# Attention by 32 units of half a head instead of 16 heads, with even and odd key tiles summed apart

### What is the reference?

```python
x = L0_attn_x                                   # (1, 2048, 128)
h = layernorm(x) * (1 + ca) + sa
x = x + ga * _L0_attn_ref(h, ...)               # selective scan
h = layernorm(x) * (1 + cb) + sb
x = x + gb * _L0_ffn_ref(h, ...)                # 8 experts, 2 a token
...
# third step: softmax attention, 16 heads of 8 channels, 2048 tokens
q = _apply_rope((h @ Wq.T + bq).reshape(b, l, H, HD).transpose(0, 2, 1, 3), cos, sin)
k = _apply_rope((h @ Wk.T + bk).reshape(b, l, H, HD).transpose(0, 2, 1, 3), cos, sin)
v = (h @ Wv.T + bv).reshape(b, l, H, HD).transpose(0, 2, 1, 3)
scores = jnp.einsum('bhsd,bhed->bhse', q, k) * (1.0 / np.sqrt(HD))
attn = jax.nn.softmax(scores, axis=-1)
out = jnp.einsum('bhse,bhed->bhsd', attn, v).transpose(0, 2, 1, 3).reshape(b, l, e)
x = x + ga1 * (out @ Wo.T + bo)
...                                             # fourth step: 8 experts again
```

### What was edited?

The work is cut into 32 units of half a head (1024 queries). The maxima run one unit and 8 items ahead of the scores, in the same pairs beside each score item. The values matmuls handle two key tiles of one unit at a time: column groups 0 and 1 take the even tile for the two sets of 512 queries, groups 2 and 3 the odd tile. Even and odd tiles thus have outputs and sums of their own, which are stored apart and added on VectorE at the end of the attention. The output bank is copied once a unit (32 times, before 16), each copy is stored by 6 DMAs (before 5), and the one transposed row of a unit comes after its key tile 10 (before: after tiles 6 and 12 of a head). The probabilities' buffer keeps its size, as 8 half tiles. The wait constants and helpers that follow from this are left out below.

```diff
-STORES = NC + 1
+STORES = NC + 2
+UNITS = 2 * NH
+STEPS = KT // 2
+PROBS = 8
...
-SN = len(MAXIMA)
+SN = len(MAXIMA) // 2
 RING = 3
 DIRECT = 10
 LEAD = 8
-ROWS_AFTER = (6, 12)
+ROW_AFTER = 10
 ROWS = 2 * SHIFT * TPC
 ROW_LOADS = 16 * 2
-ENTRIES = 2 * KT + 2
-def entry(kt, hf, rows=True):
-    return 2 * kt + hf + (rows and sum(kt > after for after in ROWS_AFTER))
-ROW = [entry(after, 1) + 1 for after in ROWS_AFTER]
+def row_item(unit):
+    return 1 + (KT + 1) * (unit - 1) + ROW_AFTER + 1 if unit else 0
+def score_item(unit, kt):
+    return 1 + (KT + 1) * unit + kt + (kt > ROW_AFTER and unit + 1 < UNITS)
+ITEMS = score_item(UNITS - 1, KT - 1) + 1
...
-        sums = sb("sums", [128, SPAN])
+        sums = sb("sums", [128, 2, SPAN])
...
-        probs = attn_sb("probs", [128, 4, L])
+        probs = attn_sb("probs", [128, PROBS, HALF])
...
-        attnT = h0T
+        attnT = [h0T, normT]
...
+                def store(unit):
+                    h, hf, k = unit // 2, unit % 2, unit % 2
+                    sp.wait_ge(o_copied, unit + 1)
+                    if unit == 2 * (NH - UN):
+                        for b in range(2):
+                            sp.wait_ge(o_stored[b], 16 * STORES * (NH - UN))
+                        for a in range(2):
+                            sp.dma_start(sums[0:h * HD, a, :], sums_dram[a, 0:h].rearrange("h j t -> (h j t)").rearrange("(p t) -> p t", t=SPAN)).then_inc(o_in, 16)
+                            sp.dma_start(attnT[a][0:h * HD, :], o_dram[a, 0:h * HD].rearrange("r j t -> r (j t)")).then_inc(o_in, 16)
+                    for a in range(2):
+                        if h < NH - UN:
+                            sums_at = sums_dram[a, h, 2 * hf:2 * hf + 2, :]
+                        else:
+                            sums_at = sums[h * HD + 4 * hf:h * HD + 4 * hf + 4, a, :]
+                        sp.dma_start(sums_at, o_sb[HD + 64 * a:HD + 64 * a + 33:32, k, :]).then_inc(o_stored[k], 16)
+                        for side in range(2):
+                            c, at = 2 * hf + side, 64 * a + 32 * side
+                            if h < NH - UN:
+                                o_at = o_dram[a, h * HD:(h + 1) * HD, c, :]
+                            else:
+                                o_at = attnT[a][h * HD:(h + 1) * HD, c * C:(c + 1) * C]
+                            sp.dma_start(o_at, o_sb[at:at + HD, k, :]).then_inc(o_stored[k], 16)
...
+                    if u == 1:
+                        load_rows(0)
+                for unit in range(UNITS):
+                    h = unit // 2
+                    if unit:
+                        store(unit - 1)
+                    if unit + 1 < UNITS:
+                        load_rows(unit + 1)
+                    if unit % 2 and h + UN < NH:
+                        sp.wait_ge(s2_ps, score_item(unit, KT - 1) + 1)
                         load_q(sp, h + UN, h % UN)
                         load_k(sp, h + UN, h % UN)
-                store_head(NH - 1)
+                store(UNITS - 1)
...
+                def maxima(n):
+                    h, p = n // (2 * SN), n % (2 * SN)
+                    u = h % UN
                     qt, c, side = MAXIMA[p]
-                    if p == (DIRECT if hs == 0 else 0):
-                        pe.wait_ge(stack_in[u], turn * (16 * STACK_LOADS) + 16 * STACK_LOADS)
-                    bank = ring(hs, u, p)
-                    if hs == 0 and p < DIRECT:
+                    if n == DIRECT or (h and p == 0):
+                        pe.wait_ge(stack_in[u], (h // UN + 1) * (16 * STACK_LOADS))
+                    if n >= RING:
+                        pe.wait_ge(s1_read, n - RING + 1)
+                    bank = psum[:, 4 + n % RING, :]
+                    if n < DIRECT:
                         mm(bank, qkT[0][0:HD, qt * 128:(qt + 1) * 128], qkT[1][0:HD, c * C:(c + 1) * C],
                            start=True, stop=True).then_inc(s1_ps, 1)
                         return
                     mm(bank, q_stack[side_rows(side), u, 0, at:at + 128], k_stack[side_rows(side), u, c * C:(c + 1) * C],
                        start=True, stop=True).then_inc(s1_ps, 1)
...
-                def values(h, u, kt, rows):
-                    if kt == 0:
+                def values(unit, step):
+                    h = unit // 2
+                    if step == 0:
                         pe.wait_ge(v_head_ready, h + 1)
-                        pe.wait_ge(o_copied, h + 1)
-                    pe.wait_ge(p_ready, h * ENTRIES + (entry(kt, 1, rows) + 5))
-                    for j in range(NC):
-                        i = mm(psum[32 * j:32 * j + VM, 7, :], v_head[:, u, kt, :], probs[:, kt % 4, j * C:(j + 1) * C],
-                               start=kt == 0, stop=kt == KT - 1)
+                        if unit:
+                            pe.wait_ge(o_copied, unit)
+                    pe.wait_ge(p_ready, score_item(unit, 2 * step + 1) + 1)
+                    for a in range(2):
+                        kt = 2 * step + a
+                        for side in range(2):
+                            j = 2 * a + side
+                            i = mm(psum[32 * j:32 * j + VM, 7, :], v_head[:, h % UN, kt, :], probs[:, kt % PROBS, side * C:(side + 1) * C],
+                                   start=step == 0, stop=step == STEPS - 1)
                     i.then_inc(pv_done, 1)
-                def head(h, u, turn, following=NH):
-                    def ahead(e):
-                        d, q = (1, e + LEAD) if e + LEAD < 2 * KT else (2, e + LEAD - 2 * KT)
-                        if d > following:
-                            return [lambda: None] * 2
-                        return [lambda p=p: maxima(h + d, (u + d) % UN, p, turn + (u + d) // UN) for p in (2 * q, 2 * q + 1)]
+                def unit_work(unit):
+                    h, hf = unit // 2, unit % 2
                     for kt in range(KT):
-                        for hf in range(2):
-                            upper, lower = ahead(2 * kt + hf)
-                            upper()
-                            n = entry(kt, hf, following)
-                            if kt == 0:
-                                pe.wait_ge(rows_in[hf], h * ROW_LOADS + ROW_LOADS)
-                            pe.wait_ge(p_ready, h * ENTRIES + (n + 3))
-                            scores(u, kt, hf, n % 2, 0, 1)
-                            scores(u, kt, hf, n % 2, 0, 0)
-                            scores(u, kt, hf, n % 2, 1, 1)
-                            scores(u, kt, hf, n % 2, 1, 0).then_inc(s2_ps, 1)
-                            lower()
-                        if kt:
-                            values(h, u, kt - 1, following)
-                        elif h:
-                            values(h - 1, (u - 1) % UN, KT - 1, True)
-                        if following and kt in ROWS_AFTER:
-                            hf = ROWS_AFTER.index(kt)
-                            row(h + 1, hf, h * ENTRIES + (2 + ROW[hf]), ROW[hf] % 2)
-                for p in range(SN):
-                    maxima(0, 0, p)
-                for p in range(RING):
-                    maxima(1, 1, p)
+                        ahead = SN * (unit + 1) + 2 * (kt + LEAD)
+                        if ahead < SN * UNITS:
+                            maxima(ahead)
+                        if kt == 0:
+                            pe.wait_ge(rows_in[hf], h * ROW_LOADS + ROW_LOADS)
+                        n = score_item(unit, kt)
+                        pe.wait_ge(p_ready, n - 1)
+                        scores(unit, kt, 0, 1)
+                        scores(unit, kt, 0, 0)
+                        scores(unit, kt, 1, 1)
+                        scores(unit, kt, 1, 0).then_inc(s2_ps, 1)
+                        if ahead < SN * UNITS:
+                            maxima(ahead + 1)
+                        if kt % 2:
+                            if kt > 1:
+                                values(unit, kt // 2 - 1)
+                            elif unit:
+                                values(unit - 1, STEPS - 1)
+                        if kt == ROW_AFTER and unit + 1 < UNITS:
+                            row(unit + 1)
+                for n in range(SN + RING):
+                    maxima(n)
                 pe.wait_ge(v_all_ready, TILES)
-                for hf in range(2):
-                    row(0, hf, hf, hf)
-                for p in range(RING, 2 * LEAD):
-                    maxima(1, 1, p)
-                for h in range(NH):
-                    head(h, h % UN, h // UN, following=NH - 1 - h)
-                values(NH - 1, UN - 1, KT - 1, False)
+                row(0)
+                for n in range(SN + RING, SN + 2 * LEAD):
+                    maxima(n)
+                for unit in range(UNITS):
+                    unit_work(unit)
+                values(UNITS - 1, STEPS - 1)
...
+                def exponentials(unit, kt):
+                    n, key = score_item(unit, kt), KT * unit + kt
```

(222 more changed lines are left out.)

5 lines of the change are left out of this document (2 added, 3 removed).

### What does the profiler show before the change?

One profiled execution on the slowest core, in us unless ns is written; L12 is line 12 of the kernel. 1 busy time (PEld: TensorE's weight loads), 2 busy tenths in 40 slices (PEclk: granted clock), 3 DMA queues, 4 the chain that ended last, 5 costly groups with the idle time before them and its releaser, 6 DMA issues.

```text
span 1349.3 us, 20537 instructions
## 1 busy us (share of the span) xinstructions
PE 1165.4 (86%) x7616; PEld 566.3 (42%) x7616; DVE 956.5 (71%) x1563; ACT 736.8 (55%) x1054; POOL 313.8 (23%) x306
## 2 busy tenths in 40 slices
PE   7756776877876999999999999999999997858885
PEld 5422236777863223233333233333233321647775
DVE  2599975444038799999999999999999940451112
ACT  2743322344444027877877777877877786312122
POOL 0089840457526000000000000000000000106662
PEclk9979986887989559999999999999999998659898
DMA  2056502465651400111100010100011000035665
GB/s 94 8 181 208 188 0 77 126 188 181 197 166 54 134 13 2 30 30 30 30 26 7 29 31 30 30 27 7 29 30 30 4 3 3 1 97 184 217 215 174
DMA packets 59619, 104.88 MB, mean 78 GB/s; under 512 B 10256, under 2 KB 24336, under 8 KB 59136
## 3 DMA queue, kind: packets, MB, share of 16 engines
q1 hardware_dynamic: 54176, 91.96, 21.5%
q0 software_dynamic: 4992, 10.23, 2.4%
q10 hardware_dynamic: 352, 1.38, 0.3%
HBM read 90.55 MB, written 12.68 MB: 77 GB/s over the span
## 4 chain that ended last, share of the span: by engine, by line
PE 67%; DVE 11%; issue 8%; DMA 5%; ACT 4%; POOL 2%; another core or an unknown queue 1%; SPq 1%; DVEq 0%; POOLq 0%; ACTq 0%
PE psum L785 17%; PE psum L776 15%; PE psum L763 13%; PE psum L899 5%; PE psum L888 4%; DVE tile_max L1750 3%; PE psum L632 2%; DMA w2r<-w 2%; PE psum L612 1%; DVE ssm_h L1474 1%; PE psum L759 1%; ACT probs L1105 1%; PE psum L623 1%; DMA x_got<-xtok_dram,get_row 1%
## 5 line engine op out<-in xcount | busy, mean ns | idle before, releaser
L1750 DVE TENSOR_REDUCE tile_max<-psum 128x1 f32<-128x512 f32 x1024 | 636.9, 683 | 15.4 <-PE psum L759 9.1
L1105 ACT ACTIVATE probs<-psum 128x1024 f32<-128x1024 f32 x512 | 496.5, 1021 | 137.1 <-PE psum L776 136.0
L763 PE MATMUL psum<-k_stack,q_stack 64*128 64x512 bf16 x1014 | 357.1, 398 | 1.9 <-DVE tile_max L1750 1.7
L776 PE MATMUL psum<-q_stack,k_stack 64*128 64x512 bf16 x1024 | 285.1, 381 | 1.3 <-ACT probs L1105 0.7
L785 PE MATMUL psum<-probs,v_head 128*32 128x512 f32 x2048 | 272.7, 605 | 0.6 <-ACT probs L1105 0.6
L763 PEld LDWEIGHTS psum<-k_stack,q_stack 64*128 64x128 bf16 x1014 | 92.3, 94 | 304.5 <-DVE tile_max L1750 258.3
L1297 POOL TENSOR_TENSOR max_parts<-row_max,no_shift 128x8 bf16<-128x8 f32 x32 | 6.5, 202 | 635.6 <-DVE row_max L1743 635.6
L776 PE MATMUL psum<-q_stack,k_ext 64*128 64x512 bf16 x512 | 145.4, 379 | 0.0
L776 PE MATMUL psum<-q_stack,ln_xc 64*128 64x512 bf16 x512 | 136.8, 376 | 0.0
L899 PE MATMUL psum<-w2r,hid 128*128 128x128 f32 x624 | 94.0, 299 | 25.3 <-ACT hid L1170 16.1
L1323 POOL DMA_INDIRECT x_got<-xtok_dram,get_row x78 | 79.3, 1017 | 121.0 <-issue 72.0
(11 more groups left out here) (259 smaller groups left out, 1188.6 us busy)
## 6 DMA issues: line engine op xcount, KB each, us to landing
w1r<-w SPq DMA_DIRECT2D x78, 256.0 KB
w2r<-w SPq DMA_DIRECT2D x78, 256.0 KB
ssm_b<-bc_dram SPq DMA_DIRECT2D x32, 512.0 KB, 3.9
k_stack<-k_dram SPq DMA_DIRECT2D x60, 96.0 KB
y_in<-y_dram SPq DMA_DIRECT2D x16, 256.0 KB, 4.8
q_stack<-q_dram SPq DMA_DIRECT2D x32, 96.0 KB
bc_p<-bc_dram SPq DMA_DIRECT2D x5, 512.0 KB, 5.6
xtok_dram<-x_tok SPq DMA_DIRECT2D x8, 256.0 KB, 2.3
```

The lines of the kernel that those rows point to most:

```text
L763: mm(bank, q_stack[side_rows(side), u, 0, at:at + 128], k_stack[side_rows(side), u, c * C:(c + 1) * C], start=True, stop=True).then_inc(s1 ...
L776: return mm(psum[:, 2 * slot + side, :], k[side_rows(side), kt * 128:(kt + 1) * 128], q_stack[side_rows(side), u, part, at:at + C], start= ...
L1105: f(probs[:, kt % 4, hf * HALF:(hf + 1) * HALF], banks(2 * slot, 2), ACT.Exp, scale=SCALE).then_inc(p_ready, 1)
L1750: v.tensor_reduce(tile_max[:, qt, c:c + 1], psum[:, bank, :], AX.X, ALU.max).then_inc(s1_read, 1)
```

### How long did it take before?

| | |
|---|---|
| median of 3 executions | 1353.02 us |
| the profiled execution's own time | 1351.21 us |
| its span | 1349.3 us |
| granted TensorE clock, mean of the span | 0.905 |
| TensorE matmul busy | 1165.4 us (86%) |
| VectorE busy | 956.5 us (71%) |
| ScalarE busy | 736.8 us (55%) |
| GpSimd busy | 313.8 us (23%) |

### What did the forecast say?

The prediction took VectorE's reductions to bound the attention where the two streams overlap. Shorter lead, end, and unit ends with the row summed as 1353.0 - 17.2 + 1.5 + 3 = 1340 us, range 1334 to 1349.

### Faster or slower?

New time over old: 1.0065, so slower.

The changed kernel took 1362.93 us (median of 17 executions, 1356.73 to 1372.55), the kernel before 1353.89 us (median of 17). The ratio is 1.0065, with a 95% interval of 1.0042 to 1.0089: slower by 0.65%, where 1340 us was forecast. The profiled execution has a span of 1366.5 us.

A forecast was written before the change was run, and what follows sets the result against it.

The forecast's parts named there:

- the shorter lead: Behind the last block of maxima: 24 score items remain in place of 40, taking 17.2 us off the path to the end.
- That VectorE bounds the stretch: Where the two streams overlap: VectorE bounds the attention, 96 reductions filling 59.8 of 60 us, while ScalarE idles.
- the stream of reductions would end where it did: VectorE's stream: its 1024 reductions and the matmuls per item are left alone, so its end should not move.
- The end: Attention's end: one more store 0.7 us, sums' addition about 0.4 us, output additions mostly hidden; together 1 to 2 us.
- Twice as many unit ends: At unit ends: 16 more output copies, priced together with the row after tile 10 at 3 us.
- The row's way through memory: Row to memory and back by two loads: some 5 us with the copy, short enough against five items, 6.2 us.
- The failed step: Row after tile 10, no values matmuls in front: TensorE meets the exponential just issued; 0.1 us per 31 units, 3 us.
- the ring of three banks: At the row after tile 10: the ring should hide most of TensorE's wait, leaving 0.1 us a unit.
- The way to the other side that was named: Row late behind stack loads or extra stores, starving VectorE 1 us in each of 31 units: near 1368 us; slower 0.05.

### Why was the prediction wrong?

The kernel was forecast at 1340 us and became slower (1353.89 to 1362.93 us) because the transposed row of maxima was placed after key tile 10, between two score items (the scores of one key tile against 1024 queries) with no values matmuls in front of it. Each unit with a row lost 0.92 us by it (21.08 us against 20.16 us for half a head before). Of the 31 rows 30 fall into the stream of reductions (the last comes at 1131.6 us, behind the last reduction at 1128.6), and the stream became 27.3 us longer, more than the shorter lead gave back. With the row after tile 9 or tile 11, behind values matmuls, the same kernel took 1336.67 and 1333.80 us, where the kernel before took 1354.68 us beside them (ratio 0.984 in both). With the row left after tile 10 and the values matmuls put in front of it, it took 1331.41 us (0.985). With only its rows moved to such bare places, the kernel before took 1381.71 us, 27.0 us more.

- **That VectorE bounds the stretch: right, but only half of it.** VectorE reduces a block in 0.62 us and was busy for 59.8 of 60 us. The part that was left out: TensorE had no spare time either. Two score items with four blocks of maxima and one step of values take it 2.49 us (699.71 to 702.20 us), and VectorE needs the same 2.49 us for the four blocks. Right behind the row's wait, with VectorE starving, TensorE's step took 2.48 us (712.34 to 714.82 us), so it was not VectorE that held it at this pace. What TensorE loses, neither can make good later, and the forecast that the stream of reductions would end where it did failed by the 27.3 us.
- **The shorter lead, 16 score items fewer behind the last reduction, 17.2 us: right.** From the last reduction to the first spreading matmul 14.9 us went, and 15.6 us with the row after tile 9; the forecast had 17.2 less 1.1 for the store and the sums' addition, 16.1 us.
- **The end (one more store, the addition of the sums and the outputs), 1 to 2 us: right.** The sums' addition took 0.43 us, and the four additions ran beside the spreading and held the first product up by 0.6 us; the fourth was not late.
- **Twice as many unit ends: no cost.** With the row behind values matmuls a unit took 20.17 us with all its copies and stores, as half a head did before with half as many.
- **The row's way through memory: right.** With one item less for it, after tile 11, nothing was lost.
- **The failed step: "TensorE meets the exponential just issued; the ring of three banks should hide most. I estimate 0.1 us for each of 31 units, 3 us".** The meeting was seen, but priced by a buffer and not by the engine's timeline. The row uses one of the two pairs of banks that score items take in turn, so the scores of tile 11 go into the banks that the exponential of tile 10 is reading. They started 1.93 us after those of tile 10 (709.66 to 711.59 us); two items side by side without a row are 0.66 us apart. The step of two items with the row in it took 3.68 us, and 2.76 us with the row after tile 9, where the exponential runs while TensorE is at work on values matmuls for 1.0 us: these 0.92 us are the loss of a unit. The ring holds three blocks, 1.9 us of VectorE's work, but it is already used to bridge those values matmuls in every pair of items: VectorE starved 0.48 and 0.62 us all the same. The term was 27.3 us, not 3, and all of it was the row; the output copies that the forecast put into the same term cost nothing. With it the forecast's own sum gives 1353.0 - 17.2 + 1.5 + 27.3 = 1364.6 us, beside the measured 1362.93.
- **The way to the other side that was named** (a late row, 1 us in each unit) had the size right by luck (1368 us, 1 us a unit) and the cause wrong: with one item less for the row's way nothing was lost.

What counts is the exponential's end, not that the row parts two blocks of maxima. With the row issued ahead of its block of maxima, so that both blocks ran side by side again, the kernel took 1361.46 us and a unit 21.10 us, with the same 0.64 us of idle.

The Trainium skill, "Perfetto Trace Analysis", section "Optimization Strategy", says that a gap which repeats on the engine that ought to be saturated can mean that SBUF or PSUM had no room for the next tile; the trace agrees, with 27 waits of about 0.64 us in 560 us, each for one of two pairs of banks. The Trainium skill, "TensorE: Matmul & The Clock Gate", section "The mechanism", says that matmuls start and end in program order; the trace agrees: in the gap from 710.96 to 711.59 us the next block of maxima and the values matmuls stayed behind the waiting scores.

### What carries over to other kernels?

A small item that takes a turn in a pair of buffers costs by what stands next to it: put it behind the longest work that needs neither buffer, and compute the start of the next item from the end of the last reader of its buffer. Before counting on a ring to hide a gap, see in the timeline whether the ring is already in use for a regular gap, and whether the engine behind it has time to catch up. Where two engines each need 2.49 us for the same piece of work, as here, a wait of either lengthens the whole stretch unless a buffer between them has room left.

### What was not expected of the hardware?

The profile's idle tells less than the loss: it puts 0.64 us down to TensorE at each row, but the unit became 0.92 us longer, and the scores after the row began 1.27 us later than their neighbours do. Matmul records that stand alone (0.39 us each, where couples follow each other in 0.22 us) fill part of the lost time as busy, so the length of a period between two like instructions is the safer measure: from values matmuls to values matmuls it is 3.68 us with the row in the bare place and 2.76 us with the row behind values matmuls, which gives the 0.92 us at once.
